# First routing of a two-layer cross-attention and mixture-of-experts kernel: choosing and placing a batch ahead of scaling the next

## What was changed

The first two batches of `x` are loaded during the masked attention, into space that a later weight uses. In `route0_stage` VectorE takes the maxima and picks the experts of batch b between the parts of the normalization of batch b+1, and places b in front of the addition for b+2. TensorE and ScalarE get a matching order, and ScalarE makes the exponentials of a batch right behind its logits. GpSimd only issues the indirect writes: VectorE makes the slot numbers for them, in two buffers, and GpSimd no longer waits for a batch's writes before the next batch's. The one-hot marks are bf16, and their sum over four choices is two additions instead of a reduction. `place` multiplies all four tiles in one instruction. Slots and weights stay on the chip. `Router` is also the tail's, so `pick` and `place` change there too.

```diff
@@ -388,6 +388,8 @@
                 sp.dma_start(c["wo0"][:, :, :], io["L0_xattn_w_out"].rearrange("(k p) f -> p k f", p=P)).then_inc(s["next_in"], 16)
                 sp.dma_start(c["wr0"][:, :, :], io["L0_ffn_router_w"].rearrange("(k p) e -> p k e", p=P)).then_inc(s["next_in"], 16)
                 sp.dma_start(c["bo0"][:, :], io["L0_xattn_b_out"].rearrange("(a f) -> a f", a=1).to_broadcast([P, D])).then_inc(s["next_in"], 16)
+                for b in range(2):
+                    sp.dma_start(c["x_first"][b], io["x"][b].rearrange("(t p) f -> p t f", p=P)).then_inc(s["next_in"], 16)
                 sp.wait_ge(s["blank_made"], 2)
...
                             sp.dma_start(c[f"w{w}"][:, :, :], io[f"L1_xattn_w_{w}"].rearrange("(k p) f -> p k f", p=P)).then_inc(s["next_in"], 16)
                     for block, filled in blanks[3 * n - 3:3 * n]:
                         sp.dma_start(block, filled[:, :]).then_inc(s["blank_out"], 16)
-                sp.wait_ge(s["next_in"], 16 * 5)
+                sp.wait_ge(s["next_in"], 16 * 7)
                 sp.wait_ge(s["blank_out"], 16 * len(blanks))
 
...
@@ -538,40 +540,39 @@
         v.tensor_copy(self.expert[:, :].rearrange("p (t j) -> p t j", t=NT), self.best_at[:, :, 0:self.top])
         v.drain()
         full = [P, self.R, self.E]
-        v.tensor_tensor(self.hot[:, :, :], self.c["expert_no"][:, 0:self.E].rearrange("p (o e) -> p o e", o=1).to_broadcast(full),
-                        self.tail(self.expert[:, :]).to_broadcast(full), ALU.is_equal)
-        v.drain()
+        last = v.tensor_tensor(self.hot[:, :, :], self.c["expert_no"][:, 0:self.E].rearrange("p (o e) -> p o e", o=1).to_broadcast(full),
+                               self.tail(self.expert[:, :]).to_broadcast(full), ALU.is_equal)
         if self.top == 1:
-            return v.tensor_copy(self.chosen[:, :, :], self.hot[:, :, :])
+            return last
         with self.nc.allow_low_precision(reason="zeros and ones"):
-            return v.tensor_reduce(self.chosen[:, :, :], self.hot[:, :, :].rearrange("p (t j) e -> p t e j", t=NT), AX, ALU.add)
-
-    def place(self, ps_pos):
+            v.drain()
+            hot = self.hot[:, :, :].rearrange("p (t j) e -> p t j e", t=NT)
+            v.tensor_tensor(self.pairs[:, :, :, :], hot[:, :, 0:2, :], hot[:, :, 2:4, :], ALU.add)
+            v.drain()
+            return v.tensor_tensor(self.chosen[:, :, :], self.pairs[:, :, 0, :], self.pairs[:, :, 1, :], ALU.add)
+
+    def place(self, ps_pos, slot_write, weight, slot_read=None):
 
         v = self.nc.vector
-        earlier = ps_pos[:, 0:NT * self.E].rearrange("p (t e) -> p t e", t=NT)
-        for t in range(NT):
-            rows = slice(t * self.top, (t + 1) * self.top)
-            v.tensor_tensor(self.hot_pos[:, rows, :], self.hot[:, rows, :],
-                            earlier[:, t:t + 1, :].to_broadcast([P, self.top, self.E]), ALU.mult)
-            v.drain()
-            v.tensor_tensor(self.before[:, :], self.before[:, :], self.chosen[:, t, :], ALU.add)
+        earlier = ps_pos[:, 0:NT * self.E].rearrange("p (t o e) -> p t o e", t=NT, o=1)
+        v.tensor_tensor(self.hot_pos[:, :, :].rearrange("p (t j) e -> p t j e", t=NT),
+                        self.hot[:, :, :].rearrange("p (t j) e -> p t j e", t=NT),
+                        earlier.to_broadcast([P, NT, self.top, self.E]), ALU.mult)
+        with self.nc.allow_low_precision(reason="small whole numbers"):
+            v.tensor_reduce(self.more[:, :], self.chosen[:, :, :].rearrange("p t e -> p e t"), AX, ALU.add)
         v.drain()
         v.tensor_reduce(self.pos[:, :], self.hot_pos[:, :, :], AX, ALU.add)
+        v.tensor_tensor(self.before[:, :], self.before[:, :], self.more[:, :], ALU.add)
+        v.tensor_scalar(self.slot[:, :], self.expert[:, :], float(self.cap), None, ALU.mult)
+        v.tensor_tensor(weight, self.best[:, :, 0:self.top], self.tail(self.rsum[:, :]).to_broadcast([P, NT, self.top]), ALU.mult)
         v.drain()
-        v.tensor_scalar(self.fits[:, :], self.pos[:, :], float(self.cap), None, ALU.is_lt)
-        v.tensor_scalar(self.pos[:, :], self.pos[:, :], float(self.cap - 1), None, ALU.min)
+        v.tensor_scalar(self.over[:, :], self.pos[:, :], float(self.cap), None, ALU.is_ge)
+        v.scalar_tensor_tensor(out=self.slot[:, :], in0=self.pos[:, :], scalar=float(self.cap - 1), in1=self.slot[:, :],
+                               op0=ALU.min, op1=ALU.add)
         v.drain()
-        v.tensor_scalar(self.skip[:, :], self.fits[:, :], -SKIP, SKIP, ALU.mult, ALU.add)
-        v.tensor_scalar(self.slot[:, :], self.expert[:, :], float(self.cap), None, ALU.mult)
-        v.tensor_tensor(self.weight[:, :].rearrange("p (t j) -> p t j", t=NT), self.best[:, :, 0:self.top],
-                        self.tail(self.rsum[:, :]).to_broadcast([P, NT, self.top]), ALU.mult)
-        v.drain()
-        v.tensor_tensor(self.slot[:, :], self.slot[:, :], self.pos[:, :], ALU.add)
-        if self.drop:
-            v.tensor_tensor(self.weight[:, :], self.weight[:, :], self.fits[:, :], ALU.mult)
-        v.drain()
-        return v.tensor_copy(self.slot_read[:, :], self.slot[:, :])
+        if slot_read is not None:
+            v.tensor_copy(slot_read, self.slot[:, :])
+        return v.scalar_tensor_tensor(out=slot_write, in0=self.over[:, :], scalar=SKIP, in1=self.slot[:, :], op0=ALU.mult, op1=ALU.add)
 
     def exponentials(self, logits):
...
-
-    def scatter(self, b, target, rows, done, copied):
-
-        pool = self.nc.gpsimd
-        pool.tensor_tensor(self.slot_skip[:, :], self.slot[:, :], self.skip[:, :], ALU.add).then_inc(copied, 1)
-        pool.drain()
-        pool.tensor_copy(self.slot_write[:, :], self.slot_skip[:, :])
-        pool.drain()
-        for r in range(self.R):
-            pool.indirect_dma_start(out=target, out_offset=bass.IndirectOffsetOnAxis(ap=self.slot_write[:, r:r + 1], axis=0),
-                                    in_=rows[:, r // self.top, :], in_offset=None, bounds_check=self.E * self.cap - 1,
-                                    oob_is_err=False).then_inc(done, 16)
-        pool.wait_ge(done, b * (16 * self.R) + 16 * self.R)
@@ -670,70 +658,61 @@
 
 def route0_stage(nc, c, io, d):
...
         with nc.Block() as block:
             @block.sync
             def _(sp):
-                def load(b):
-                    sp.dma_start(x4[b % 2][:, :, :], io["x"][b].rearrange("(t p) f -> p t f", p=P)).then_inc(s_in[b % 2], 16)
-
-                def save(b):
+                def leave_sum(b):
                     sp.wait_ge(s["summed"], b + 1)
                     if b + 2 < B:
-                        load(b + 2)
+                        sp.dma_start(x4[b % 2], io["x"][b + 2].rearrange("(t p) f -> p t f", p=P)).then_inc(s[f"x_in{b + 2}"], 16)
                     sp.dma_start(d["x1"][b].rearrange("(t p) f -> p t f", p=P), x1[b % 2][:, :, :]).then_inc(s_x[b % 2], 16)
 
-                def save_choice(b):
-                    sp.wait_ge(s["placed"], b + 1)
-                    sp.dma_start(d["slots0"][b], r.slot_read[:, :]).then_inc(s["slots_saved"], 16)
-                    sp.dma_start(d["weights0"][b], r.weight[:, :]).then_inc(s["slots_saved"], 16)
-
-                load(0)
-                load(1)
-                save(0)
-                save(1)
-                save_choice(0)
-                save(2)
-                save_choice(1)
-                save(3)
-                save_choice(2)
-                save_choice(3)
+                for b in range(B):
+                    leave_sum(b)
                 for i in range(2):
                     sp.wait_ge(s_x[i], 16 * B // 2)
-                sp.wait_ge(s["slots_saved"], 32 * B)
 
             @block.gpsimd
             def _(pool):
                 for b in range(B):
                     pool.wait_ge(s["placed"], b + 1)
-                    r.scatter(b, d["xe0"], xn[b], s["scattered"], s["slots_free"])
+                    for i in range(R):
+                        nc.gpsimd.indirect_dma_start(out=d["xe0"], out_offset=bass.IndirectOffsetOnAxis(ap=slot_write[b % 2][:, i:i + 1], axis=0),
+                                                     in_=xn[b][:, i // TOP0, :], in_offset=None, bounds_check=E0 * CAP0 - 1,
+                                                     oob_is_err=False).then_inc(s_scattered[b % 2], 16)
+                for i in range(2):
+                    pool.wait_ge(s_scattered[i], 16 * R * B // 2)
 
...
             @block.tensor
             def _(pe):
-                def product(b):
-
+                def turn_o(b):
                     if b >= 1:
                         pe.wait_ge(s["summed"], b)
                     for k in range(KD):
                         for t in range(NT):
                             last = nc.tensor.transpose(ps_y[k][:, t * P:(t + 1) * P], c["o"][:, b, t, k * P:(k + 1) * P], c["ident"][:, :])
                     last.then_inc(s["o_turned"], 1)
+
+                def product(b):
```

(138 more changed lines are left out.)

## What the kernel has to compute

```python
x = x + _L0_xattn_ref(_layernorm(x), ctx_1024, ctx_1024, ...)   # ... out @ w_out + b_out
x = x + _L0_ffn_ref(_layernorm(x), L0_ffn_router_w, L0_ffn_w1, L0_ffn_w2)

# _L0_ffn_ref: T = 2048 tokens, E = 64, K = 4, CAP = 256, I = 128
logits = x @ router_w
probs_all = jax.nn.softmax(logits, axis=-1)
top_p, top_i = jax.lax.top_k(probs_all, K)
...
buf = jnp.zeros((E, CAP, h)).at[expert_id, pos].set(perm_x)   # pos: how many earlier tokens chose this expert
h1 = jnp.einsum('ech,ehf->ecf', buf, w1)
g = jax.nn.silu(h1[..., :I]) * h1[..., I:]
y = jnp.einsum('eci,eih->ech', g, w2)
out = jnp.zeros((T, h)).at[token_idx].add(y[expert_id, pos] * perm_probs[:, None])
```

## Where the time went without the edit

| what | value |
|---|---|
| median of three runs | 1542.43 us |
| profiled execution, its own time | 1543.22 us |
| span of the profiled execution | 1541.5 us |
| TensorE busy | 1400.4 us (91%) |
| VectorE, ScalarE, GpSimd busy | 796.0, 657.5, 552.5 us |
| indirect writes of the first routing | 64, starting from 388.2 to 483.3 us |
| TensorE busy in 463 to 484 us | 5.29 of 21.00 us |
| TensorE busy in 484 to 492 us | 0.95 of 8.00 us |

### One profiled run, no edit

The page is one execution under the profiler, slowest core; times in us unless marked ns, Lnnn a source line. Parts: engine busy times, 40 slices in busy tenths (PEclk is TensorE's granted clock), DMA queues, the critical chain, the costliest instruction groups (busy, mean ns, idle before and its releaser), DMA issues. The chain is left out here.

```text
span 1541.5 us, 23302 instructions
## 1 busy us (share of the span) xinstructions
PE 1400.4 (91%) x7248; PEld 922.5 (60%) x7248; DVE 796.0 (52%) x2250; ACT 657.5 (43%) x1444; POOL 552.5 (36%) x733
## 2 busy tenths in 40 slices
PE   6769999989793999998599999999999989999997
PEld 4446666656562777776244444444444747667786
DVE  6857777755740333330467677677566475411111
ACT  2436666643231223322356666666666021332121
POOL 1067877730664000003265736634344001222111
PEclk9979999999996999999899999999999989999999
DMA  6786554513554888986532212210100521111440
GB/s 204 228 212 194 149 200 162 160 36 123 182 214 165 269 281 284 285 281 194 219 100 88 77 55 73 66 55 29 55 28 1 127 93 69 43 45 58 147 160 23
DMA packets 178711, 209.45 MB, mean 136 GB/s; under 512 B 27493, under 2 KB 152201, under 8 KB 178608
## 3 DMA queue, kind: packets, MB, share of 16 engines
q1 hardware_dynamic: 143536, 154.07, 32.1%
q10 hardware_dynamic: 26624, 33.56, 6.0%
q0 software_dynamic: 8448, 20.55, 4.2%
HBM read 125.63 MB, written 85.03 MB: 137 GB/s over the span
## 5 line engine op out<-in xcount | busy, mean ns | idle before, releaser
L1187 POOL TENSOR_SCALAR a_prob<-a_prob,a_recip 128x512 f32<-128x512 f32 x256 | 174.9, 695 | 208.4 <-DVE a_recip L1311 207.9
L1355 ACT ACTIVATE a_prob<-a_ps_s,a_nmax 128x512 f32<-128x512 f32 x256 | 174.3, 686 | 88.2 <-DVE a_nmax L1306 80.5
L414 POOL TENSOR_SCALAR a_low<-a_low,a_nmax 128x512 f32<-128x512 f32 x256 | 174.1, 698 | 56.5 <-DVE a_nmax L471 56.2
L1306 DVE TENSOR_REDUCE a_nmax<-a_ps_s 128x1 f32<-128x512 f32 x256 | 163.6, 680 | 59.0 <-PE a_ps_s L1224 58.9
L494 ACT ACTIVATE a_pT<-a_ps_t 128x512 f32<-128x512 f32 x256 | 150.3, 601 | 101.2 <-PE a_ps_t L434 91.9
L1233 PEld LDWEIGHTS a_ps_t<-c_ident,a_prob 128*128 128x128 f32 x1024 | 110.3, 141 | 104.5 <-issue 61.6
L434 PE MATMUL a_ps_t<-c_ident,a_low 128*128 128x128 f32 x1024 | 155.5, 275 | 1.6 <-POOL a_low L414 1.6
L1233 PE MATMUL a_ps_t<-c_ident,a_prob 128*128 128x128 f32 x1024 | 141.1, 281 | 5.2 <-POOL a_prob L1187 4.7
L434 PEld LDWEIGHTS a_ps_t<-c_ident,a_low 128*128 128x128 f32 x1024 | 129.2, 142 | 25.8 <-POOL a_low L414 4.2
L981 DVE COPY e_xT<-e_ps_x 128x512 f32<-128x512 f32 x64 | 44.2, 691 | 180.6 <-PE e_ps_x L897 180.6
L1318 DVE COPY a_pT<-a_ps_t 128x512 f32<-128x512 f32 x128 | 88.3, 690 | 86.8 <-PE a_ps_t L1233 86.4
(11 more groups left out here) (260 smaller groups left out, 2188.6 us busy)
## 6 DMA issues: line engine op xcount, KB each, us to landing
scratch_xe<-a_blank SPq DMA_DIRECT2D x36, 512.0 KB, 4.5
e_rows<-scratch_xe SPq DMA_DIRECT2D x64, 256.0 KB, 4.0
e_w<-in_L_ffn_w SPq DMA_DIRECT2D x64, 256.0 KB, 2.8
scratch_y<-e_y ACTq DMA_DIRECT2D x64, 256.0 KB, 3.9
e_w<-in_L_ffn_w SPq DMA_DIRECT2D x64, 128.0 KB, 3.3
a_kT<-scratch_kT SPq DMA_DIRECT2D x16, 512.0 KB, 3.5
a_v<-scratch_v SPq DMA_DIRECT2D x16, 512.0 KB, 4.5
late_o<-in_L_ffn_inter_w SPq DMA_DIRECT2D x8, 1024.0 KB, 5.0
```

The lines of the kernel that those rows point to most:

```text
L414: nc.gpsimd.tensor_scalar(low[u % LOW][:, :], low[u % LOW][:, :], -1.0, nmax[:, u:u + 1], ALU.mult, ALU.add).then_inc(s["shifted"], 1)
L1187: nc.gpsimd.tensor_scalar(prob[w % PROBS][:, h, :], prob[w % PROBS][:, h, :], recip[:, 2 * w + h:2 * w + h + 1], 1.0, ALU.mult, ALU.mult). ...
L1306: nc.vector.tensor_reduce(nmax[:, 2 * u + h:2 * u + h + 1], ps_s[u % 2][h][:, :], AX, ALU.max, negate=True).then_inc(s["maxed"], 1)
L1355: nc.scalar.activation(prob[u % PROBS][:, h, :], ps_s[u % 2][h][:, :], ACT.Exp, bias=nmax[:, 2 * u + h:2 * u + h + 1], accum_out=total[:, ...
```

## Expected

The prediction took GpSimd's queue of 64 indirect writes to bound the first routing and move everything behind it. 13 us of gaps plus 11 us of earlier first write, less 1 for late placing, gave 1519 us, range 1511 to 1528.

## Measured

The edit saved 1.4% of the run time.

The changed kernel takes 1520.45 us (median of 4 runs, 1517.63 to 1521.23); the kernel before took 1541.13 us on the same chip in the same rounds. The ratio stated with the runs is 0.9861, with a 95% interval from 0.9848 to 0.9874 (the two medians alone give 0.9866): faster by 1.4%, about 20.7 us. The span of the profiled execution went from 1541.5 to 1519.4 us.

What follows compares the result with a forecast made beforehand.

Steps and rivals of the forecast that it cites:

- GpSimd's indirect writes end the stage, and the experts follow nearly one for one: First routing: GpSimd's 64 indirect writes end it; TensorE idles 22.8 us, and moving their end moves the experts nearly one for one.
- Three gaps between batches are worth 13 us: GpSimd's writes in the first routing: three gaps of 4.4 us over the pace, about 13 us, nearly all go.
- The first write comes 11 us earlier: First routing, batch 0: placing ends at about 376 instead of 386.28 us, GpSimd's cast and pause save another; together 11 us.
- One us is lost to late placing: First routing: VectorE's and TensorE's work per batch, 19 and 21 to 23 us against 20.6, may give back 1 us.
- what follows the last write was taken as unchanged: From GpSimd's last write to the first expert: no term of its own; the experts were to move nearly one for one.
- The early x load, slots in DRAM and the tail count for nothing: Attention, first routing and tail: x load before no wait, slots off the path, tail held by TensorE; nothing counted.
- The rival: Attention and first routing: extra loads delay first items, unspaced writes compete with stores and land late; 1548 us, slower 0.03.

## Afterwards

### Why the prediction was right, and where some of its steps missed

The main cause of the gain is the order of the engines in the first routing: the choice and placing of a batch no longer stand behind the whole normalization of the next one, and the exponentials follow the logits at once. With the old order put back alone the kernel took 1533.3 us, 0.9940 of the kernel before, where the whole change gives 0.9861; in the profile it cost 16.3 of the 22.9 us by which the stage, from TensorE's first product to the experts' first rows, had become shorter. GpSimd's freedom from waits between batches is the second cause. With a wait and a drain after each batch put back alone the kernel took 1527.38 us, 0.9896, and the way from the first write to the experts was 6.0 us longer. Between batches the two overlap: either of them alone brings gaps back, 5.2 and 9.7 us, where the whole change had removed 12.4.

- *GpSimd's indirect writes end the stage, and the experts follow nearly one for one.* Right. TensorE's wait for the first rows fell only from 22.8 to 15.2 us, since it also finished its own work 16.1 us earlier. The span lost 22.1 us: the stage's 22.9 and 0.8 of the stages ahead of it, of which the first experts gave 1.7 back.
- *Three gaps between batches are worth 13 us.* The size was right: first to last write went from 95.1 to 82.7 us, 12.4 less. The reason, GpSimd's wait for landing and its own slot arithmetic, was half of it. In the kernel before, GpSimd's slot addition ahead of batches 1 and 3 shows both kinds of wait:

```profile
411.27 0.28 POOL L597 TENSOR_TENSOR r_slot_skip<-r_slot,r_skip 128x16 f32<-128x16 f32 x1 [1.93 <-DVE r_slot_read L574]
...
461.25 0.22 POOL L597 TENSOR_TENSOR r_slot_skip<-r_slot,r_skip 128x16 f32<-128x16 f32 x1 [1.53 <-DMA scratch_xe<-r_xn,r_slot_write]
```

  Batch 3 had been placed at 454.62 us, and the landing alone made a seam of 5.2 us. Ahead of batches 1 and 2 the landing ended at 411.02 and 436.31 us, and the placing 0.1 and 0.4 us after it, so two waits lay side by side and removing one of them would have left the other. With GpSimd freed and the old order, 5.2 us of gaps came back from late placing alone; with the new order and the wait, 9.7 us.
- *The first write comes 11 us earlier.* Right in mechanism, too small: it came 13.9 us earlier, counted from the stage's start. Placing ended at 372.65, not near 376 us. The logits came 5.5 us earlier in the stage, not 4, and the 12.0 us wait for exponentials was filled entirely. The first write started 1.0 us after placing, where it had been 1.8.
- *One us is lost to late placing.* It was not: batches were placed 19.9 and 19.6 us apart, under the 20.6 that GpSimd needs, though batch 2 came in time by only 0.2 us.
- *The step that failed: what follows the last write was taken as unchanged.* From the last write to the experts' first rows it grew by 3.4 us, from 7.7 to 11.1. GpSimd closes the stage with a drain, a record of the trace that the profile's views leave out: 1.36 us in the kernel before, 5.29 us in the changed one, starting 0.2 to 0.3 us after the writes had landed. With the old order of the engines put back alone, and with the old arithmetic of the one-hot marks put back alone, it is 5.29 us again; with a wait and a drain after each 16 writes the drain behind the last batch is 1.34 us and the closing one 0.05. So its length goes with the writes since the last drain, here 64 or 16. The kernel before had paid for it in its gaps, where the drain ahead of the cast took 1.6 to 1.7 us each time, and 0.46 us ahead of batch 0, when no writes stood before it.
- *The early x load, slots in DRAM and the tail count for nothing.* Nothing in the profiles speaks against it, though none of the three was put back alone. The tail took 339.6 and 339.5 us, and the stages ahead ended 0.8 us earlier despite the loads. In the kernel before, batch 0's first addition did wait 4.0 us for x, but the next one still had to wait 0.4 us for TensorE, as it waits for TensorE in the changed kernel.

The gain of 3 us more at the front and the loss of 3.4 us at the end nearly cancel, so 1519 us stood close to 1520.45 us by more luck than its reasons deserve. The rival, early loads and unspaced writes that eat the gain, did not come: indirect writes landed in 2.5 us in the median, and in the kernel before the last write of each batch had taken 2.4 to 2.7 us.

### What to carry to other kernels

Where one engine's queue ends a stage, ask first when its first work arrives and whether the next arrives within its own pace; waits in its own program come second, and they overlap with the first. An idle stretch ends by whatever comes last, so read which engine released it, and how shortly before that the other waits had ended, before putting a price on the wait that the code shows. When a wait is taken out from between batches, look at the end of the stage for what that wait had already paid.

### What the runs showed of the hardware

A drain of GpSimd behind indirect writes took longer behind more of them. It took 5.289 us in each of three kernels that had issued 64 writes since the last one, whether these had taken 82.7 or 87.9 us from first to last, and 1.34 to 1.36 us in the two kernels that had issued 16: about 0.083 us for each write, though all had landed. All writes here are of one size, 128 rows of 1 KB, so number and bytes are not told apart, and what the drain does in that time these traces do not show. The Trainium skill, "Perfetto Trace Analysis", section "DMA Instruction — SWDGE (GPSIMD)", says that the recorded end of such an instruction is the end of making descriptors and not of moving data; here a record was 0.98 us long while the write landed after 2.5 us in the median.

The first experts start on a slow clock, and for how long differs between the profiles. In the kernel after, the windows view gives these stretches (length, busy us and instructions of TensorE, its weight loads, VectorE, ScalarE and GpSimd, then the granted clock, the DMA share and GB/s):

```profile
456.00:464.00 8.00, 0.00 (x0) 0.00 (x0) 0.00 (x0) 0.00 (x0) 0.98 (x2) 0.50 0.08 30
464.00:472.00 8.00, 3.74 (x10) 2.90 (x11) 0.69 (x1) 1.28 (x1) 0.00 (x0) 0.50 0.69 209
472.00:480.00 8.00, 7.17 (x24) 5.24 (x23) 2.02 (x4) 0.90 (x3) 0.00 (x0) 0.60 0.45 154
480.00:488.00 8.00, 7.89 (x39) 6.38 (x39) 2.06 (x5) 2.39 (x5) 0.00 (x0) 1.00 0.82 237
```

After 15.2 idle us TensorE works at 0.50, the lower of its two levels (1.2 GHz). Its products of the first two experts take 3.75 and 3.72 us there, and later ones 1.97. In the kernel before, after 22.8 idle us, only the first one was slow (3.61 us). The six profiles fall into two groups. In three (the kernel before, and the changed one with the old order of the engines or with the old arithmetic of the one-hot marks) the clock came back to 1.00 within 5.3 to 7.3 us of the first rows, one product was slow, and from first rows to first gather it took 216.8 to 217.4 us. In the other three (the changed kernel, and the two with a drain after each batch) the clock came back after 10.9 to 12.1 us, two products were slow, and it took 219.0 to 220.0 us. The idle stretch ahead does not sort them: it was 14.0 to 22.8 us in the first group and 15.2 to 21.0 in the second. Each kernel was profiled once, so whether a kernel or an execution decides this is not shown.
